# Graph attention: masks made later in each chunk, a maximum by one operand, and no narrow product at the shifts

**Profile.** One profiled execution on the slowest core, in us unless ns is written; L12 is line 12 of the kernel. 1 busy time (PEld: TensorE's weight loads), 2 busy tenths in 40 slices (PEclk: granted clock), 3 DMA queues, 4 the chain that ended last, 5 costly groups with the idle time before them and its releaser, 6 DMA issues. The chain is left out here.

```text
span 1134.8 us, 17135 instructions
## 1 busy us (share of the span) xinstructions
PE 1034.2 (91%) x5696; PEld 349.6 (31%) x5760; DVE 842.0 (74%) x1921; ACT 1046.6 (92%) x874; POOL 875.0 (77%) x722
## 2 busy tenths in 40 slices
PE   5698999999999999999999999999999999999874
PEld 3122333333333333333333233333333333233211
DVE  3876778887788778887788877887788877777501
ACT  2078999999999999999999999999999999999996
POOL 6554876978879878779769788798787797787674
PEclk9588999999999999999999999999999999999998
DMA  7791742637625466536536386254665365333000
GB/s 185 203 281 41 167 117 102 173 70 204 161 38 158 85 173 162 137 84 134 162 104 173 69 206 162 31 167 87 170 162 128 93 133 149 106 61 57 17 5 14
DMA packets 216744, 139.83 MB, mean 123 GB/s; under 512 B 197360, under 2 KB 198512, under 8 KB 216656
## 3 DMA queue, kind: packets, MB, share of 16 engines
q1 hardware_dynamic: 214112, 137.44, 48.3%
q10 hardware_dynamic: 2544, 1.29, 0.6%
HBM read 78.28 MB, written 3.07 MB: 72 GB/s over the span
## 5 line engine op out<-in xcount | busy, mean ns | idle before, releaser
L437 POOL TENSOR_TENSOR exps<-exps,mask_t 128x1024 f32<-128x1024 f32 (+3 forms) x248 | 518.5, 2093 | 198.7 <-ACT exps L600 191.7
L600 ACT ACTIVATE exps<-scores 128x1024 f32<-128x1024 f32 (+3 forms) x576 | 552.3, 1010 | 40.7 <-PE scores L970 39.2
L557 ACT ACTIVATE exps<-exps 128x2048 f32<-128x2048 f32 (+3 forms) x288 | 542.1, 1883 | 7.8 <-POOL exps L437 3.4
L633 DVE CUSTOM_DVE_ANT_0 masked_out<-turn,mask 128x1024 bf16<-128x1024 f32 (+1 forms) x368 | 449.9, 1223 | 120.3 <-PE turn L873 108.9
L970 PE MATMUL scores<-q_stack,k_stack 108*128 108x512 bf16 (+3 forms) x1152 | 394.0, 377 | 20.0 <-ACT exps L600 11.7
L873 PE MATMUL turn<-k_stack,q_stack 96*128 96x512 bf16 (+1 forms) x1128 | 364.1, 385 | 42.0 <-DVE halves L633 20.0
L898 PE MATMUL attended<-exps,values 128*32 128x512 f32 (+3 forms) x2304 | 303.0, 596 | 2.9 <-ACT exps L557 2.9
L642 DVE CUSTOM_DVE_ANT_0 masked_out<-turn,mask 128x476 bf16<-128x476 f32 (+1 forms) x368 | 239.2, 650 | 49.6 <-PE turn L873 44.5
L968 PE MATMUL scores<-mask_t,eye_b 128*128 128x512 bf16 (+3 forms) x592 | 222.5, 376 | 7.0 <-ACT exps L600 7.0
L873 PEld LDWEIGHTS turn<-k_stack,q_stack 96*128 96x128 bf16 (+1 forms) x1128 | 96.1, 100 | 323.8 <-DVE halves L633 118.7
L970 PEld LDWEIGHTS scores<-q_stack,k_stack 108*128 108x128 bf16 (+1 forms) x1152 | 108.5, 101 | 180.4 <-ACT exps L600 70.4
(11 more groups left out here) (90 smaller groups left out, 367.7 us busy)
## 6 DMA issues: line engine op xcount, KB each, us to landing
adj_in<-in_adj_dram SPq DMA_DIRECT2D x88, 750.0 KB, 5.8
q_stack<-part SPq DMA_DIRECT2D x192, 46.9 KB, 2.1
k_stack<-part SPq DMA_DIRECT2D x168, 46.9 KB, 2.1
adj_in<-in_adj_dram SPq DMA_DIRECT2D x8, 468.8 KB
x_in<-in_x_dram SPq DMA_DIRECT2D x8, 352.0 KB
residual<-in_x_dram SPq DMA_DIRECT2D x16, 128.0 KB
out_dram<-normed SPq DMA_DIRECT2D x16, 128.0 KB
mask_t<-mask SPq DMA_TRANSPOSE x96, 4.2
```

The source lines that it names most:

```text
L437: gp.tensor_tensor(exps[m, g % EXPS, :, 0:n], exps[m, g % EXPS, :, 0:n], mask_t[m, k % 2, mt, 0:n].rearrange("m (a n) -> m a n", a=1).to_b ...
L557: act.activation(both, both, ACT.Exp, scale=SCALE).then_inc(probs_ready, 1)
L600: act.activation(exps[m, g % EXPS, :, 0:width(k)], scores[m, g % 2, :, 0:width(k)], ACT.Prelu, alpha=SLOPE).then_inc(leaky_by_act, 1)
L633: ve.tensor_tensor_reduce(out=masked_out[n, 0, 0:2 * CHUNK], in0=wide[n, :, :].rearrange("n b m -> n (b m)"), in1=mask[n, k % 2, t, 0:2 * ...
```

**Starting point.**

- median of three runs: 1133.37 us (1132.95 to 1134.56)
- profiled execution, its own time: 1136.73 us
- its span: 1134.8 us
- ScalarE (ACT) busy: 1046.6 us, 92%
- TensorE (PE) busy: 1034.2 us, 91%
- GpSimd (POOL) busy: 875.0 us, 77%
- VectorE (DVE) busy: 842.0 us, 74%
- mean granted clock of TensorE: 0.975 of full speed

**Computes.**

```python
scores = einsum('hbnd,hbdm->hbnm', f_self, f_other)     # f_self, f_other: x times two weights
masked = a_h * scores
masked = where(masked >= 0, masked, 0.2 * masked) / sqrt(16)
masked = masked + where(a_h == 0, -1e9, 0)
attn = softmax(masked, axis=-1) * where(a_h == 0, 0, 1)
node = relu(einsum('bhnm,bhmo->bhno', attn, feats) + bias)
out = layernorm(x + node, axis=-1)
```

**Change tried.** The masks of the chunk two ahead are made at steps 3, 5, 7 and 9, or later ones that depend on the chunk's place in its graph, where they were made at steps 1, 3, 5 and 7. The maximum of the two halves is one reduction over a rearranged view of one tensor, where it was an operation with two tensors. The narrow products of the maxima are kept out of the shift slot 28 and the one behind it, as they already were of slots 10 and 11.

```diff
+        NARROW_HELD = (FINISH_AT, FINISH_AT + 1, SHIFTS_AT, SHIFTS_AT + 1)
...
                 slot = next(s for s in at if at[s] > due and (half % 2 == 1 or s not in held)
-                            and (half % 2 == 0 or s % SLOTS not in (FINISH_AT, FINISH_AT + 1)))
+                            and (half % 2 == 0 or s % SLOTS not in NARROW_HELD))
...
-            MASK_AT, RESIDUAL_AT, NORM_AT, SHIFT_AT, SPLIT_AT = (1, 3, 5, 7), 13, 23, 17, 11
+            MASK_AT = ((3, 5, 7, 9), (3, 5, 9, 11), (3, 7, 11, 16))
+            RESIDUAL_AT, NORM_AT, SHIFT_AT, SPLIT_AT = 13, 23, 17, 11
...
-                    if u in MASK_AT and k + 2 < CHUNKS:
-                        make_mask(k + 2, MASK_AT.index(u))
+                    if u in MASK_AT[k % CPG] and k + 2 < CHUNKS:
+                        make_mask(k + 2, MASK_AT[k % CPG].index(u))
...
-                ve.tensor_tensor(top[:, k % 2], halves[:, k % 2, 0], halves[:, k % 2, 1], ALU.max).then_inc(top_ready, 1)
+                ve.tensor_reduce(top[:, k % 2], halves[:, k % 2].rearrange("p a t h -> p t h a"), mybir.AxisListType.X,
+                                 ALU.max).then_inc(top_ready, 1)
```

**Predicted.** It took ScalarE as the bound: shifts 4 to 5 us, masks at most 1.3, first chunk perhaps 0.8, summed as 5 to 6 us off 1133.4 less new waits, giving 1128.5 us, range 1124 to 1134.

**After the run.** Faster: a run takes 1.4% less time than it did.

The changed kernel takes 1117.0 us (median of four runs, 1115.99 to 1119.03) against 1133.2 us before (median of four, 1132.95 to 1134.56): a ratio of 0.9856, 95% interval 0.9841 to 0.9872.

A forecast was written before the change was run, and what follows sets the result against it.

The forecast's parts named there:

- What any change can win is the time in which ScalarE stands still.: Whole loop: ScalarE is busy almost throughout, so only its few visible gaps, mostly at first chunks' shifts, can be won.
- The prediction's own prices: ScalarE, per pair of heads: two leaky activations and one exponential back to back, 1.0 us and 1.9 us each.
- The later masks only let the additions go first: GpSimd: no work moves off it; additions going first gives back 0.18 us in seven chunks, 1.3 us at most.
- That 0.18 us gap: ScalarE, early in the third chunk: idle 0.18 us behind a mask addition of GpSimd.
- The maximum takes 0.2 us in place of 1.2 us: VectorE at first chunk's shifts: about 0.2 us with one operand, not 1.20 us, so TensorE's 0.69 us buffer wait goes.
- the three gaps at the shifts: ScalarE at the shifts of a graph's first chunk: 0.28, 0.16 and 0.28 us, each waiting for scores of TensorE.
- The narrow product behind the shift product holds up the scores.: TensorE at the shifts: it waits 0.79 us for VectorE's copy; put behind these slots, it stops delaying queued scores.
- Both shift parts together save 4 to 5 us.: First chunks' shifts: maximum and narrow products remove most of 0.72 us in six or seven graphs, 4 to 5 us.
- Held products bunch up behind the shifts: TensorE after the shifts, strongest counter-case: waiting for VectorE costs 0.3 us in each of 23 chunks, giving 1140 us.
- The sum is 5 to 6 us, less what reappears as new small waits.: Whole kernel: all savings together take 5 to 6 us off 1133.4 us, less new small waits.

**Why the prediction was wrong.**

The main cause of the 16.2 us is time in which ScalarE waited and counted as busy: behind the first chunk the profiled executions differ by 16.5 us, 10.2 of them busy time of ScalarE. Most of that is the masks' doing. Between GpSimd's additions they paced ScalarE in four pairs of steps of every steady second and third chunk (3.75 us for a pair where ScalarE needs 3.61, in third chunks 3.6 against 3.37); a pair is two leaky activations and one exponential. Moving the masks alone made the kernel 6.65 us faster and, behind the first chunk, took 7.3 us off ScalarE's busy time and nothing off its idle time. With the maximum and the narrow products changed and the masks at their old steps the kernel took 1125.0 us, 9.4 us less than the kernel before that ran beside it; of the 10.6 us behind the first chunk 6.6 were idle and 4.1 busy time. Moving the masks as well gives the other 6.8 of the 16.2 us.

- *"What any change can win is the time in which ScalarE stands still."* This step failed, and the others inherit it. Activations back to back overlap, by 0.09 to 0.26 us in a second chunk after the change, so a wait as short as that takes the overlap away and shows no idle time. ScalarE's busy time fell by 10.1 us (1046.6 to 1036.5) with the same instructions. The kernel that had only the maximum and the narrow products changed lost every gap behind TensorE between 440 and 580 us and still saved 6.8 us less than the whole change. The prediction's own prices hinted at the overlap: two activations of 1.0 us and one of 1.9 us make 3.9 us, for what it calls a pair of heads and is a tile with all four, and such a pair takes 3.61 us where nothing holds it.
- *The later masks only let the additions go first and give back 0.18 us in seven third chunks, 1.3 us at most.* Right as a mechanism, wrong in place and size: 6.65 us alone. That 0.18 us gap is still there, at 0.17 us. The gain is in the pairs behind it: the exponential of each started 0.11 us after GpSimd's addition, in step with GpSimd's 3.76 us for a mask and an addition. With the masks cut to half their columns at their old steps, which leaves part of the computation out, GpSimd's period was 3.13 us and the pairs of the second chunk fell to 3.62 us, which shows that the masks' time on GpSimd did it. With the masks at their later steps GpSimd's period stayed at 3.76 us, but its additions ended 1.36 to 1.65 us ahead of their exponentials.
- *The maximum takes 0.2 us in place of 1.2 us and frees TensorE ahead of the shifts.* Right as a mechanism: 0.19 us, and with it alone the first two of the three gaps at the shifts went. Its size was wrong, since the long maximum was looked for only in first chunks. Alone it gave 8.1 us; by the chunks' starts about 3.1 us of that lie in first chunks, 2.5 us in third and 0.95 us in second ones, at whose shifts the rows of ScalarE in the kernel before show no gap between 440 and 590 us.
- *The narrow product behind the shift product holds up the scores.* Right: with these products alone moved, the second and the third gap went and the kernel took 7.0 us less.
- *Both shift parts together save 4 to 5 us.* Too small: 9.4 us measured. By the chunks' starts 6.1 us lie in six first chunks, where the visible gaps of 0.72 us in each come to 4.3 us: in the first chunk of graph 4 the ninth to eleventh pair took 4.43, 3.90 and 4.03 us, 1.5 us more than three pairs of 3.61.
- *Held products bunch up behind the shifts and cost 0.3 us in each of 23 chunks.* It did not happen: with the products alone moved, no kind of steady chunk got longer.
- *The sum is 5 to 6 us, less what reappears as new small waits.* The terms named, 4 to 5, 1.3 and 0.8 us, add up to 6.1 to 7.1 us, still far below 16.2. Something was lost between the parts: alone they sum to 21.7 us by their medians, and by the chunks' lengths, where the very first chunk is left out, to 19.7 against 16.5 us. Most of that is no new wait: 2.2 us lie between the maximum and the narrow products, which relieve the same waits at the shifts. New waits did appear: where the masks no longer held ScalarE, a third chunk's ninth pair took 3.85 us behind TensorE, against 3.37 us with the maximum alone.

What could have been read before: in the second and third chunk of graph 4 each of the additions at steps 0 to 8 ended 0.11 to 0.12 us ahead of its exponential, and those of the later steps 0.77 us or more. An exponential that starts the same tenth of a microsecond behind another engine's instruction, pair after pair, is waiting for it, whatever the idle column says.

**What to carry to other kernels.**

On an engine whose instructions overlap, judge a stretch by start to start and compare with the fastest stretch of the same work; a busy share near 100% does not say that the engine sets the pace. Then look for another engine whose own period is the same number, and put its optional work where it has slack. When several small waits are removed together, expect one part to uncover another: here one part alone lost 0.34 us of 0.57 at the next obstacle, and the sum of the parts was larger than the whole.

**What the runs showed of the hardware.**

VectorE's maximum with two operands in SBUF ended when GpSimd's addition ended, whenever it began. In the kernel before it began at 495.15 and took 1.20 us, to 496.35; the addition beside it, in the same timeline:

```profile
494.17 2.14 POOL L437 TENSOR_TENSOR exps<-exps,mask_t 128x1024 f32<-128x1024 f32 x1
```

It ended at 496.31. With the masks alone moved, the maximum of a later third chunk falls elsewhere in the addition (timeline of all engines):

```profile
573.59 2.00 POOL L438 TENSOR_TENSOR exps<-exps,mask_t 128x952 f32<-128x952 f32 x1
...
575.04 0.57 DVE L654 TENSOR_TENSOR top<-halves 128x16 f32<-128x16 f32 x1
```

It took 0.57 us and ended at 575.61, the addition at 575.59. In all 22 chunks in which an addition was under way, in either of these two kernels, the two ends lie within 0.05 us of each other; in the one without it took 0.18 us. The reduction with one operand took 0.19 us in all 23 of the kernel after. The masked maxima, which read one operand from PSUM and one from SBUF, took 1.21 to 1.23 us throughout, beside such additions too. The Trainium skill, "SBUF — State Buffer", section "Who interferes with whom", says that a VectorE instruction with two SBUF inputs contends with a GpSimd instruction that reads SBUF, and that a reduction never does; the trace agrees, 0.57 to 1.20 us in these rows against 0.19.

In the very first chunk the clock of TensorE differed. TensorE stood still for as long ahead of the shift product there, before and after (timelines of TensorE, 88 to 106 us):

```profile
98.45 0.58 PE L862 MATMUL turn<-eye_b,shift_parts 128*32 128x128 bf16 x4 [2.60 <-POOL shift_parts L473]
```

```profile
96.59 0.38 PE L865 MATMUL turn<-eye_b,shift_parts 128*32 128x128 bf16 x4 [2.63 <-POOL shift_parts L475]
```

Windows of the kernel before and of the kernel after (length, TensorE busy, granted clock, DMA share, GB/s):

```profile
90.00:97.00 7.00, 5.85 (x33) 1.00 0.00 0
97.00:101.00 4.00, 2.55 (x14) 0.63 0.00 0
101.00:105.00 4.00, 3.78 (x13) 0.51 0.45 93
```

```profile
90.00:97.00 7.00, 4.37 (x27) 1.00 0.00 0
97.00:101.00 4.00, 3.77 (x20) 1.00 0.27 57
101.00:105.00 4.00, 3.85 (x24) 1.00 0.38 78
```

Before, the granted clock fell from 2.4 to 1.2 GHz at about 98 us, near the end of this wait, and stayed there to 105 us; after, it stayed at 2.4 GHz. The first chunk took 53.25 us in that profile and 49.27 us in this one. The profiled execution of before took 1136.73 us, 3.5 us above its median, so most of this is probably not in the 16.2 us, and why the clock fell in one and not in the other is not settled.
